# Two items of ScalarE's instruction order swapped in the attention pipeline: the roots of the next pair's norms behind the second sequence's probabilities

## The diff under test

ACT's order within a turn is altered: `probabilities(i, 1)` now stands ahead of `roots(i + 1)`. No instruction, wait or buffer is added or removed, and the order of the other engines is as it was.

```diff
                 if live(i + 1):
                     squares_and_values(i + 1)
                 outputs(i, 0)
+                probabilities(i, 1)
                 if live(i + 1):
                     roots(i + 1)
-                probabilities(i, 1)
                 if live(i - 2):
                     expert_input(i - 2, T_BANK)
```

## What the kernel has to compute

```
h = layernorm(W_word[x] + W_pos + W_seg[mask]) * gamma + beta
z = layernorm(h)
q, k, v = split(z @ [Wq; Wkv].T)
q = q / (norm(q) + 1e-6);  k = k / (norm(k) + 1e-6)
q, k = rotate(q), rotate(k)
attn = softmax(where(mask, q @ k.T / 4, -inf))
h = h + (attn @ v) @ Wproj.T
z = layernorm(h)
w = top2(z @ W_gate + b_gate)
h = h + sum_e w[e] * (relu(z @ W1[e] + b1[e]) @ W2[e] + b2[e])
```

## Baseline

| | |
|---|---|
| median of 3 runs | 352.01 us (351.35 to 352.35) |
| profiled execution, its own time | 351.77 us |
| its span | 350.0 us |
| PE busy | 233.0 us (67%) |
| DVE busy | 208.1 us (59%) |
| ACT busy | 130.7 us (37%) |
| POOL (GpSimd) busy | 141.0 us (40%) |
| mean granted TensorE clock | 0.832 |

### Its profile

The page is one execution under the profiler, slowest core; times in us unless marked ns, Lnnn a source line. Parts: engine busy times, 40 slices in busy tenths (PEclk is TensorE's granted clock), DMA queues, the critical chain, the costliest instruction groups (busy, mean ns, idle before and its releaser), DMA issues.

```text
span 350.0 us, 5730 instructions
## 1 busy us (share of the span) xinstructions
PE 233.0 (67%) x1394; PEld 164.5 (47%) x1394; DVE 208.1 (59%) x737; ACT 130.7 (37%) x263; POOL 141.0 (40%) x137
## 2 busy tenths in 40 slices
PE   0003369695979799697889875321999999999000
PEld 0002133253536364363646355220899999998000
DVE  0036656354694848759363332465688888888285
ACT  1024136355554726665473632100333334333000
POOL 3768475784406051240503132172045454545200
PEclk9999859787887969898796986555799999999755
DMA  5993874252301010010100053045235454552497
GB/s 167 324 262 50 229 194 60 38 69 31 45 4 60 0 47 15 1 62 1 62 0 31 30 182 120 0 138 153 61 107 150 132 142 106 138 126 71 115 347 266
DMA packets 30652, 36.18 MB, mean 103 GB/s; under 512 B 3998, under 2 KB 28320, under 8 KB 30368
## 3 DMA queue, kind: packets, MB, share of 16 engines
q1 hardware_dynamic: 18240, 19.20, 18.7%
q0 software_dynamic: 8016, 12.63, 15.5%
q10 hardware_dynamic: 4368, 4.02, 3.5%
HBM read 23.33 MB, written 13.42 MB: 105 GB/s over the span
## 4 chain that ended last, share of the span: by engine, by line
PE 49%; DVE 13%; issue 12%; DMA 10%; ACT 7%; POOL 6%; SPq 1%; POOLq 0%; DVEq 0%; ACTq 0%
PE ps L615 7%; PE ps L464 6%; PE ps L465 5%; PE ps L466 5%; PE ps L592 5%; DMA raw<-y_rows 4%; PE ps L677 3%; PE ps L511 3%; PE ps L513 3%; PE ps L698 2%; DMA h<-w_pos 2%; ACT prob L752 2%; POOL h L354 2%; PE ps L541 2%; POOL x_rows L400 2%
## 5 line engine op out<-in xcount | busy, mean ns | idle before, releaser
L446 POOL DMA_INDIRECT y_rows<-yd,to_row x39 | 38.2, 980 | 49.5 <-DVE yd L1252 47.4
L400 POOL DMA_INDIRECT x_rows<-rows,dest x32 | 32.4, 1011 | 46.9 <-DVE dest L1108 39.6
L752 ACT ACTIVATE prob<-ps,rn 128x512 f32<-128x512 f32 x64 | 38.6, 686 | 12.6 <-PE ps L513 12.6
L373 POOL TENSOR_TENSOR rstd<-var_e,half 128x2 f32<-128x2 f32 x16 | 13.3, 831 | 56.0 <-DVE var_e L966 51.5
L740 ACT ACTIVATE xT_hi<-ps 128x256 fp32r<-128x256 f32 x39 | 15.0, 386 | 42.4 <-PE ps L677 42.4
L354 POOL DMA_INDIRECT h<-w_word,widx x16 | 25.5, 1591 | 10.1 <-DMA h<-w_pos 6.3
L474 PE MATMUL ps<-cf,xn 128*128 128x128 f32 x32 | 6.4, 336 | 34.0 <-ACT xn L768 31.4
L354 POOL DMA_INDIRECT h<-w_seg,sidx x16 | 26.4, 1648 | 4.5 <-issue 4.3
L464 PE MATMUL ps<-w_hi,xT_hi 128*128 x78 | 26.1, 334 | 0.5 <-ACT xT_hi L740 0.5
L592 PE MATMUL ps<-wp,yT 128*128 128x256 f32 x64 | 25.8, 576 | 0.0
L930 DVE BATCH_NORM_STATS2 bn<-h 128x6 f32<-128x256 f32 x32 | 12.0, 418 | 22.6 <-DMA h<-w_seg,sidx 22.3
(11 more groups left out here) (124 smaller groups left out, 582.2 us busy)
## 6 DMA issues: line engine op xcount, KB each, us to landing
qst<-x_rows SPq DMA_DIRECT2D x39, 129.0 KB, 2.3
raw<-w SPq DMA_DIRECT2D x4, 1024.0 KB, 13.7
raw<-y_rows SPq DMA_DIRECT2D x16, 256.0 KB, 5.9
prob<-b SPq DMA_DIRECT2D x2, 1024.0 KB, 6.3
out<-h ACTq DMA_DIRECT2D x8, 256.0 KB, 5.5
h<-w_pos SPq DMA_DIRECT2D x3, 512.0 KB, 11.5
x_rows<-pad_rows ACTq DMA_DIRECT2D x1, 903.0 KB, 10.9
y_rows<-yd,to_row POOLq DMA_INDIRECT x39, 3.3
```

Source lines behind the costliest of these rows:

```text
L400: nc.gpsimd.indirect_dma_start(out=x_rows, out_offset=bass.IndirectOffsetOnAxis(ap=dest[:, t, k:k + 1], axis=0), in_=rows[:, t % (2 * RBUF ...
L446: nc.gpsimd.indirect_dma_start(out=y_rows, out_offset=bass.IndirectOffsetOnAxis(ap=to_row[:, t:t + 1], axis=0), in_=slot_y[:, n, :], in_of ...
L752: nc.scalar.activation(prob[:, a, g, :], bank(S_BANK + g), ACT.Exp, scale=rn[:, p % 2, c:c + 1]).then_inc(probs_ready, 1)
```

## Expected

A loop through ACT, DVE and PE was taken to set the pace in the attention turns. The sum was 352.0 + 13.4 (later roots) - 3 (clock) = 362.4, rounded up to 363 us, range 358 to 367.

## Timing with the edit

New time over old: 1.0398, so slower.

With the change the kernel takes 365.27 us (median of 3 runs, 363.88 to 366.11) where it took 352.01 us. The ratio is 1.0398, 95% interval [1.0315, 1.0481]: slower by 13.3 us. The profiled execution took 365.27 us, its span is 363.4 us against 350.0, and its mean granted clock is 0.815 against 0.832.

The account below looks back on a forecast made before the run.

Parts of the forecast that it names:

- the main term: Attention turns: DVE's norms wait for later roots, so a turn grows by 1.9 to 2.2 us, 13.4 us in all.
- DVE waits for the roots: On DVE: four exponentials on ACT stand between its sum of squares and the roots, delaying its norms.
- The size of the wait: At DVE's norms: they start about 2.2 us later, from 2.40 us of exponentials that start 0.55 us earlier.
- What absorbs it: Idle time in front of the gate's result and the places takes up at most 0.3 of the 2.2 us.
- The earlier exponentials release nothing: On ACT and PE: the gate's input comes no earlier, and the second values matmuls stand behind the gate.
- the clock gives some back: On PE: added waiting falls into the half-clock stretch, so less work may run there; 0.5 us a turn, about 3 us off.
- The rival outcome: Places wait for PE's second values matmuls, DVE's delay is absorbed, 0.55 us kept in six turns: 348.7 us; faster 2%.

## Looking back

### Why the direction and the main term were right, and what failed

**The main cause: DVE waits for the roots.** With four exponentials ahead of the roots on ScalarE (ACT), VectorE (DVE) sat idle for 2.20 us in front of its first norm item in six turns, where before the roots were ready as it came free, and for 2.98 us instead of 0.66 in the seventh. DVE's norms, query staging, statistics and routing stand behind it in order, and the end of that list starts TensorE's (PE's) next turn, so the wait is in the loop that sets the pace. What shows it: the changed kernel in which DVE doesn't wait for the roots, its norms reading the squared norms instead, took 353.36 us beside 352.88 for the kernel before on the same chip, while the changed kernel took 365.27 us beside 352.01 on its own. The Trainium skill (Trainium Architecture — The Big Picture, Inside one NeuronCore) says that each engine runs its own instruction stream and meets the others only through semaphores. The trace agrees: DVE's 2.20 us of idle time ended with ScalarE's root, in one turn at 127.73 us with the first norm item at 127.76, while DVE's own work stayed the same (208.1 us busy before, 208.2 after).

**The size of the wait.** The prediction was 2.2 us later per turn from the length of the four exponentials (2.40 us) less their earlier start. The start of the norms, counted from DVE's sum of squares, on which the roots wait, went from 1.51 to 3.80 us, which is 2.29. Two exponentials ahead of the roots instead of four left 1.04 us of idle time and gave 358.07 us, 5.9 us more than the kernel before, so the cost scales with what stands in front.

**What absorbs it.** The prediction let the idle time of DVE in front of the gate's result (the experts' scores, with which the routing begins) and of the places (with which it ends) take up at most 0.3 us, so 1.9 to 2.2 a turn, 0.8 in the last, together 13.4 us. Measured from the sum to the end of DVE's list: 2.29 in the two turns without routing, 2.07 to 2.09 in the four with it, 0.78 in the last, together 13.67 us. This step held; only the turns without routing took up none and lie 0.1 us above its range.

**The earlier exponentials release nothing.** Right. The kernels without DVE's wait took 353.36 us with the changed order and 351.91 us with the order before, so no gain is seen. PE's next items wait for the gate's input, which ACT copies after both exponentials and roots; from DVE's sum to that copy it was 3.63 us before (117.99 to 121.62) and 3.67 after (123.96 to 127.63).

**The step that failed: the clock gives some back.** The prediction took off 0.5 us a turn, 3 us in all, on the ground that added waiting would fall into the stretch in which PE runs at half clock, and so less work would run there. It then added 0.6 in rounding. In the trace the half-speed stretches grew along instead. One of them after (windows: busy us and count of PE, weight loads, DVE, ACT, GpSimd; the PE clock is the third number from the end, 0.50 is 1.2 GHz):

```profile
106.00:108.00 2.00, 1.49 (x8) 0.00 (x0) 1.97 (x8) 0.00 (x0) 0.00 (x0) 0.53 0.01 4
108.00:110.00 2.00, 0.22 (x2) 0.13 (x2) 1.58 (x15) 0.18 (x1) 0.69 (x1) 0.50 0.02 4
110.00:112.00 2.00, 1.55 (x7) 1.21 (x8) 1.27 (x5) 1.39 (x3) 0.88 (x1) 0.50 0.00 0
112.00:114.00 2.00, 2.00 (x6) 1.64 (x6) 0.15 (x1) 0.38 (x1) 1.39 (x3) 0.50 0.18 66
114.00:116.00 2.00, 2.00 (x7) 1.53 (x7) 0.35 (x1) 0.00 (x0) 1.70 (x2) 0.50 0.36 132
116.00:118.00 2.00, 1.84 (x13) 0.68 (x13) 1.93 (x8) 0.71 (x2) 0.41 (x2) 0.91 0.18 66
```

Before, such a stretch began with a mean of 0.60 in the window from 123 to 125 us and ended with 0.69 in that from 129 to 131, so about 7 us; this one takes about 10. Of the six that begin between 60 and 190 us after the change four do; before, none of the seven in that stretch lasted longer than about 7. The clock fell near 106 us, after 2 us in which PE had been busy for 1.18. PE was then busy only 0.22 of the 2 us from 108 to 110 while DVE worked off its delayed list, and after that for 5.55 of the 6 us from 110 to 116 at half clock. So the added waiting did fall into slow stretches: in the parts of the turns that wait for DVE's list the mean clock was 0.83 to 0.89 before and 0.74 to 0.82 after. But the stretches got longer, and the parts that run mostly through PE met no less half clock than before (means of 0.74 to 0.86 after, of 0.76 to 0.95 before). Over the six parts of the turns that run mostly through PE, from the end of DVE's list to the next sum of squares, the net was +0.50 us (80.94 to 81.44, from one trace of each kernel), with single turns between -0.99 and +1.38. So nothing of the 3 us is seen to come back, and the interval of the measured ratio, which starts at 1.0315 or 363.1 us, leaves out the sum with it, 362.4. Without the term the prediction is 352.0 + 13.4 = 365.4 us, and 365.9 with the +0.50; the predicted 363 was low by this term. That 365.4 lies so near the 365.27 us is in part luck, as smaller differences outside these parts, -0.23 us ahead of the loop and about -0.5 behind it, cancel those inside. For the kernel with two exponentials ahead of the roots, a sum without a clock term gave 6.1 us over the kernel before, and 5.9 were measured.

The ground for the term was misread as well. The prediction took a turn in which the clock was back at 0.93 in the window of 147 to 149 us to be one with a longer idle gap. The gap is there, 1.06 us of PE, but behind the rise of the clock and not ahead of it:

```profile
145.00:147.00 2.00, 1.64 (x9) 0.82 (x6) 1.44 (x11) 1.18 (x3) 0.00 (x0) 0.50 0.00 0
...
148.49 0.41 PE L499 MATMUL ps<-cf,kst 128*128 128x128 f32 x2 [1.06 <-ACT yd L740]
```

A mean of 0.93 in the window of 147 to 149 us puts the rise near 147.3 us, and PE's gap runs from about 147.4 to 148.49. Ahead of it PE's longest gap in that turn was 1.95 us, as in the turn that stayed at half clock until about 130 us.

The Trainium skill (TensorE: Matmul & The Clock Gate, What's actually happening) says that the engine's clock is gated to half by default and released by activity. By that rule added idling is no refund, and the trace agrees for the sum, while two turns went the other way (one at a mean clock of 0.86 after and 0.82 before, 0.70 us shorter, and the first, 0.99 us shorter at 0.74 after and 0.76 before).

**The rival outcome.** The way to a faster kernel, 348.7 us, was that DVE's delay is absorbed and the exponentials' earlier start, 0.55 us a turn, is kept, because the places wait for PE's second values matmuls (the second sequence's exponentials times the values). These had indeed been the last releaser in the chain before; but DVE's list ended at nearly the same moment (125.08 beside 125.14 us in one turn), so there was no slack to absorb anything. What stays open is why single runs of one kernel differ by up to 7 us (348.99 to 356.18 for the kernel before); the mean granted clock alone doesn't order them: the two shortest runs had 0.846, but the longest 0.838, and those from 351.7 to 353.8 us between 0.831 and 0.838. When in a turn the half clock falls is a candidate, but no experiment separated it.

### What to carry to other kernels

When two items of one engine are swapped, look at who waits for each: a small item (here 0.6 us of roots) that feeds a long serial list on another engine belongs ahead of a large one (2.4 us of exponentials) whose reader is held up by something else anyway. The earlier start of the large item is worth nothing unless its reader is released by it, and the small item's delay is paid nearly in full where the list behind it has next to no gaps (2.1 of 2.3 us a turn here, 2.3 where no routing followed). Don't credit a wait with giving clock back; count it as zero unless a trace shows it.

### What was not expected of the hardware

PE's clock fell without a long idle stretch before it. Before the change the longest gap of PE in the turn from 118 to 125 us was 1.95 us, closed by very short gate matmuls at 122.28, and the granted clock was 0.60 in the window of 123 to 125. In the changed kernel the part of the turn from the places to the next sum of squares took 13.95 us at a mean clock of 0.77 in one turn and 12.51 at 0.86 in the next, with 66 weight loads in both and ACT, DVE and GpSimd busy as long within 0.1 us: 1.4 us between two turns of one kernel that differ in the clock. One and the same wait, 2.20 us a turn, did not move the clock in one direction: across four turns of the changed kernel the mean clock of that part went 0.77, 0.86, 0.81 and 0.80.
